# Transformer layer with a routed expert stage on one core: expert blocks from within the last attention step, routing in half blocks, second bias by one product into the residual

## The chip, the cores and the metric

One core of one Trainium2 chip runs the whole layer. The metric is the device time of one execution in microseconds (us). Engines run their own instruction streams in order and meet at semaphores: PE (matmul), DVE (vector), ACT (scalar), POOL (GpSimd), SP (issues the direct DMAs). POOL issues the indirect DMAs (gather and scatter by rows).

## The reference

All in fp32, x is (4, 512, 128), 16 heads of 8, 8 experts of width 512, two experts a token:

```python
x = x + attention(layernorm(x), qw, kw, vw, ow)        # causal, softmax, no biases
z = layernorm(x)
logits = z @ Wg + bg
top 2 of 8 experts, their two shares by softmax
h = z @ W1[e] + b1[e]                                  # (tokens, 512) per expert
a = gelu(h) for even e, silu(h) for odd e
y = a @ W2[e] + b2[e]                                  # (tokens, 128)
x = x + share_1 * y[expert_1] + share_2 * y[expert_2]
```

## The kernel before

Attention runs in 16 steps (4 batches x 4 groups of 4 heads), each cut into 12 slots. `plan(n)` lists the events of step n slot by slot, and every engine walks the same list (`MAIN`) and does its part of each event. In a slot: scores of step n+2 (PE L487, row maxima by DVE L819), scores less the maximum, transposed, of step n (PE L504, exp by ACT L660, the causal cut by POOL L1172), and the product with V of step n-1 (PE L517, copied out by ACT L666). `PER_BATCH` puts the work of a whole batch into slots of that list: (name, offset in steps, slot, parts). For each batch that is: layer norm 1, projections, output projection, layer norm 2, the gate, and the routing. Routing is a chain of small DVE instructions on 128x32 or less: `choose` (13 steps: the two largest logits), `masks`, `rank` (PE counts tokens in front of each token by expert), `place` (row number of each token), `spread` (POOL L1145: 8 indirect DMAs write the batch's rows, each with its token number, into `x_rows`, sorted by expert), `table` (from the counts: which 128-row block of `x_rows` is processed in which place), `share` (the two weights).

Blocks: each of 39 blocks is 128 rows of one expert. 17 are known to be full ahead of the last batch (9 after batch 1, 8 more after batch 2, `PHASES`), 22 follow from the last batch's table. After `MAIN` every engine loops over beats -1, 0, 1, ...; `TAIL[beat]` holds the events that are left of attention step 15 and of batch 3's norm and routing. In a beat each engine does, in this order:

- SP (`load_block`): waits until block s-4 has its bias and its row numbers are copied, then loads the block's rows and its W1 into ring buffers of 4, both on one semaphore.
- PE: TAIL events; `turn(beat+1)` (transpose, L588); `up(beat)` (4 products with W1, 8 matmuls, L596); `down(beat-3)` (8 matmuls, L607), which waits for gelu, multiply and for the `y` of the block two before it, since `ps_y` has two banks.
- ACT: TAIL events; `save_xt(beat+1)` (L701); `tanh(beat)` (L708); `gelu(beat-1)` (L713), which waits for `multiply(beat-1)`.
- DVE: TAIL events; `add_b1(beat)` (L1024); `address(beat)` (copies row numbers, L1053 or L1056); `multiply(beat-1)` (L1034); `save_y(beat-4)` (L1042: scale and b2 on the way from PSUM).
- POOL: TAIL events; `write_y(beat-4)` (L1153, indirect DMA of 128 rows to `y_rows`).

The b2 tile holds all experts' second bias in every partition. When SP has loaded block 14, it writes zeros (L454) behind the end of each expert's rows. After the last block the rows of `y_rows` are loaded batch by batch (L461), weighed by ACT (L734) and DVE (L1062, L1068) with the two shares, added to the residual `xs` and stored (L464). A token t*128+p of a batch lies in partition p, tile t.

## Time and profile before

| | |
|---|---|
| median of 3 runs | 343.58 us (342.08 to 344.41) |
| profiled execution | 343.29 us, of which 341.5 us from the first to the last instruction |
| mean granted PE clock | 0.934 of full |
| busy share of the span | PE 79%, DVE 75%, PE weight load 56%, ACT 54%, POOL 41% |
| DMA | 38.9 MB, mean 114 GB/s |

A line of the profile names engine, source line and tiles. Each time is a start within the span or a duration; a bracket behind a row of the timeline gives how long the engine sat idle before it and which instruction ended that.

### The profile page before, as it was taken

The numbers are of one execution on the slowest core, as the hardware profiler recorded it, in microseconds if no ns is written. First come the engines' busy times: TensorE is split into PE (matmuls) and PEld (weight loads), VectorE is DVE, ScalarE is ACT, GpSimd is POOL, SyncE is SP. The second block draws the span as 40 slices with busy tenths as digits, with TensorE's granted clock in tenths as the row PEclk, the third lists the DMA queues.
The fourth block names the chain that finished last, engine by engine and source line by source line (L and its number), as shares of the span: only waits on it lengthen the run. The fifth ranks groups of instructions, "written<-read, shape, count | busy, mean of one in ns | idle before, by whom it ended". The sixth has DMA issues, their size and how long they took to land.

```text
span 341.5 us, 6831 instructions
## 1 busy us (share of the span) xinstructions
PE 271.2 (79%) x1871; PEld 189.6 (56%) x1871; DVE 255.3 (75%) x999; ACT 186.0 (54%) x377; POOL 139.1 (41%) x188
## 2 busy tenths in 40 slices
PE   0169987999999998999889998569775999998600
PEld 0025644556565554656455534469774989988600
DVE  4959997788889987798987756176995777776516
ACT  1040585777866677666637755155553566665314
POOL 6910132222324267223682345513477344443610
PEclk9995899999999999999989989589998999999965
DMA  4245146133640235511210000635569557544156
GB/s 129 87 132 161 55 146 208 39 87 89 188 155 23 78 112 166 156 46 56 62 56 3 0 4 15 202 79 141 144 185 175 160 160 203 168 151 136 34 160 209
DMA packets 35989, 38.93 MB, mean 114 GB/s; under 512 B 6084, under 2 KB 23110, under 8 KB 35952
## 3 DMA queue, kind: packets, MB, share of 16 engines
q1 hardware_dynamic: 33680, 34.27, 35.2%
q0 software_dynamic: 2272, 4.22, 3.9%
q8 instruction: 16, 0.26, 0.3%
q14 instruction: 21, 0.17, 0.2%
HBM read 25.74 MB, written 13.06 MB: 114 GB/s over the span
## 4 chain that ended last, share of the span: by engine, by line
PE 37%; DVE 21%; issue 18%; POOL 10%; DMA 6%; ACT 3%; SPq 2%; POOLq 1%; DVEq 0%; ACTq 0%
PE banks L487 10%; POOL y_rows L1153 9%; PE banks L517 8%; DVE scratch L819 7%; PE banks L504 7%; DVE first_w L829 2%; PE banks L596 2%; POOL x_rows L1145 2%; PE banks L545 2%; PE banks L527 2%; PE banks L538 2%; PE banks L561 1%; DMA q_stack<-neg_max 1%; DMA k_planes<-k_lo 1%; PE banks L607 1%
## 5 line engine op out<-in xcount | busy, mean ns | idle before, releaser
L819 DVE CUSTOM_DVE_ANT_0 scratch<-banks,causal 128x128 bf16<-128x128 f32 (+3 forms) x256 | 113.1, 486 | 15.3 <-PE banks L487 14.9
L660 ACT ACTIVATE p_t<-banks 128x512 f32<-128x512 f32 (+1 forms) x176 | 91.0, 560 | 47.3 <-PE banks L504 45.5
L487 PE MATMUL banks<-k_stack,q_stack 128*128 128x256 f32 (+2 forms) x256 | 87.2, 394 | 10.7 <-DVE row_max L819 6.9
L1172 POOL TENSOR_SCALAR_AFFINE_SELECT p_t<-p_t 128x512 f32<-128x512 f32 x64 | 41.3, 653 | 104.4 <-ACT p_t L660 104.2
L487 PEld LDWEIGHTS banks<-k_stack,q_stack 128*128 128x128 f32 x256 | 46.5, 202 | 41.7 <-DVE row_max L819 24.5
L504 PE MATMUL banks<-q_stack,k_stack 128*128 128x512 f32 (+1 forms) x176 | 67.1, 389 | 2.0 <-DMA q_stack<-neg_max 2.0
L1153 POOL DMA_INDIRECT y_rows<-y_s,to_s x39 | 38.2, 980 | 44.1 <-DVE y_s L1042 42.0
L607 PE MATMUL banks<-w_s,a_s 128*128 x312 | 44.4, 287 | 6.6 <-DVE y_s L1042 5.0
L517 PE MATMUL banks<-p_t,v_ones 128*32 128x128 f32 (+3 forms) x512 | 48.0, 451 | 1.6 <-ACT pv_s L666 0.9
L1024 DVE TENSOR_TENSOR h_s<-banks,b_s 128x512 f32<-128x512 f32 x39 | 27.0, 692 | 28.2 <-PE banks L596 26.8
L596 PE MATMUL banks<-xt_s,w_s 128*128 128x128 f32 x312 | 43.6, 285 | 2.4 <-ACT xt_s L701 2.4
L607 PEld LDWEIGHTS banks<-w_s,a_s 128*128 128x128 f32 x312 | 38.6, 195 | 10.7 <-issue 10.0
L708 ACT ACTIVATE t_s<-h_s 128x512 f32<-128x512 f32 x39 | 24.6, 631 | 32.2 <-DVE h_s L1024 32.1
L596 PEld LDWEIGHTS banks<-xt_s,w_s 128*128 128x128 f32 x312 | 40.2, 202 | 2.6 <-ACT xt_s L701 2.6
L504 PEld LDWEIGHTS banks<-q_stack,k_stack 128*128 128x128 f32 x176 | 33.5, 192 | 8.8 <-ACT p_t L660 3.4
L1145 POOL DMA_INDIRECT x_rows<-x2n,slots x32 | 31.6, 988 | 13.3 <-issue 8.8
L713 ACT ACTIVATE a_s<-h_s 128x512 f32 x39 | 24.6, 630 | 8.3 <-DVE a_s L1034 8.2
L1034 DVE SCALAR_TENSOR_TENSOR a_s<-t_s,h_s 128x512 f32<-128x512 f32 x39 | 26.7, 684 | 0.0
L517 PEld LDWEIGHTS banks<-p_t,v_ones 128*32 128x32 f32 x512 | 10.7, 108 | 21.8 <-issue 19.3
L819 DVE DVE_READ_ACCUMULATOR2_ANT row_max<- 128x1 f32 x256 | 21.2, 83 | 0.0
L588 PE MATMUL banks<-ident,x_s 128*128 128x128 f32 x39 | 11.7, 300 | 7.9 <-DMA w_s<-W 7.7
L538 PE MATMUL banks<-ident,xn 128*128 128x128 f32 x16 | 2.9, 311 | 15.3 <-DVE xn L803 15.3
(145 smaller groups left out, 292.6 us busy)
## 6 DMA issues: line engine op xcount, KB each, us to landing
w_s<-W SPq DMA_DIRECT2D x47, 256.0 KB, 2.8
k_stack<-k_planes SPq DMA_DIRECT2D x15, 256.0 KB
q_stack<-q_planes SPq DMA_DIRECT2D x60, 48.0 KB
x_s<-x_rows SPq DMA_DIRECT2D x39, 64.5 KB, 1.8
q_planes<-q_hi SPq DMA_DIRECT2D x8, 256.0 KB, 2.9
k_planes<-k_hi SPq DMA_DIRECT2D x8, 256.0 KB, 3.7
p_t<-y_rows SPq DMA_DIRECT2D x4, 512.0 KB, 5.5
q_planes<-q_lo SPq DMA_DIRECT2D x4, 256.0 KB, 3.1
```

The costliest lines, as they stand in the source:

```text
L487: last = nc.tensor.matmul(ps_scores[:, unit % RING, 2 * P * at:2 * P * at + width], q_stack[:, n % GROUPS, r, t * P:(t + 1) * P], k_stack[ ...
L504: nc.tensor.matmul(ps_shifted[:, unit % RING, 0:len(heads) * PT_WIDTH[j]], k_stack[:, n % GROUPS, j * P:(j + 1) * P], q_stack[:, n % GROUP ...
L517: last = nc.tensor.matmul(ps_pv[32 * r:32 * r + 32, j * P:SEQ], v_ones[:, j, R * (n % GROUPS) + r], p_t[:, n % 2, at:at + PT_WIDTH[j]], st ...
L596: last = nc.tensor.matmul(ps_h[:, s % 2, f * P:(f + 1) * P], w1_s[:, s % STAGED, f * P:(f + 1) * P], xt_s[:, s % 2], start=True, stop=True ...
L607: last = nc.tensor.matmul(ps_y[:, s % 2, 0:P], a_s[:, s % RING_A, 0, f * P:(f + 1) * P], w2_s[:, bass.ds(expert_of(at), 1), f].rearrange(" ...
L660: nc.scalar.activation(p_t[:, n % 2, at:at + size], ps_shifted[:, unit % RING, 0:size], ACT.Exp, scale=SCALE).then_inc(exp_done, 1)
L819: nc.vector.tensor_tensor_reduce(out=scratch[:, count % 4, 0:width], in0=ps_scores[:, unit % RING, 2 * P * at:2 * P * at + width], in1=cau ...
L1024: nc.vector.tensor_tensor(h_s[:, s % RING_A].rearrange("p (f t) -> p f t", f=FT), ps_h[:, s % 2].rearrange("p (f t) -> p f t", f=FT), b1_s ...
L1034: nc.vector.scalar_tensor_tensor(out=a_s[:, s % RING_A, 0], in0=t_s[:, s % 2], scalar=1.0, in1=h_s[:, s % RING_A], op0=ALU.add, op1=ALU.mu ...
L1145: nc.gpsimd.indirect_dma_start(x_rows, bass.IndirectOffsetOnAxis(ap=slots[:, c, t:t + 1], axis=0), x2n[:, c, t], None)\
L1153: nc.gpsimd.indirect_dma_start(y_rows, bass.IndirectOffsetOnAxis(ap=to_s[:, s % (2 * WRITES):s % (2 * WRITES) + 1], axis=0), y_s[:, s % WR ...
L1172: nc.gpsimd.affine_select(out=diag, in_=diag, compare_op=ALU.is_ge, fill=0.0, base=0, pattern=[[0, R], [1, P]], channel_multiplier=-1)\
```

## The change

- Slots: layer norm 2, gate and routing of batches 0 to 2 are listed 2 to 5 slots earlier; `spread` is cut into 8 single DMAs, of which 3 go into slots 3 to 5 and 5 into slot 8.
- `TAIL` has two places in a beat: (beat, 0) ahead of it as before, and (beat, 1), which on PE is between `up` and `down`, on DVE between `add_b1`/`address` and `multiply`, on ACT between `tanh` and `gelu`. Batch 3's routing runs from (3, 0) to (10, 1), where it ran in beats 2 to 12. Step 15's product with V moves behind `turn(0)`, its transposes behind `turn`/`up` of beat 0.
- The first 8 blocks wait for the table of batch 1 alone, no longer for that of batch 2 (`tables_for`).
- Rows have a ring of 12 and a semaphore of their own; the row load of block s waits until the results of block s-12 are written, the W1 load until `up(s-4)` is done. `turn` waits for rows alone.
- b2 leaves `save_y`, which becomes an ACT copy with a scale behind `gelu` in the beat. For each batch the two shares are laid out by expert (`bias`, 3 DVE instructions), transposed (PE, ACT) and multiplied with b2 in one product of 512 columns over 32 rows (`bias_project`), and DVE adds it to the residual.
- For the first 17 blocks the row numbers are no longer copied; `write_y` takes them from the rows' own tile.
- Token 4p+t lies in partition p, tile t. So loads and stores move longer pieces, and the two ACT copies that bring tokens in and out of that order (`xn_t` and `pv_s`) read or write every fourth element.

```diff
@@ -122,39 +123,50 @@
...
     ("k_project", -4, 8), ("v_project", 0, 10), ("attn_transpose", 5, 6), ("project", 5, 8),
-    ("ln2_stats", 5, 9, 0), ("ln2_stats", 5, 10, 1), ("ln2_stats", 5, 11, 2), ("ln2_stats", 6, 0, 3, 4),
-    ("ln2_power", 6, 0), ("ln2_normalise", 6, 2, 0, 1), ("ln2_normalise", 6, 3, 2), ("ln2_normalise", 6, 4, 3),
-    ("x2_transpose", 6, 6), ("gate", 6, 8), ("choose", 6, 9, 0), ("choose", 6, 10, 1, 2), ("choose", 6, 11, 3, 4),
-    ("choose", 7, 0, 5, 6), ("choose", 7, 1, 7, 8), ("choose", 7, 2, 9, 10), ("choose", 7, 3, 11, 12),
-    ("gap_power", 7, 3), ("masks", 7, 4), ("rank", 7, 6), ("place", 7, 7, 0, 1), ("place", 7, 8, 2, 3, 4),
-    ("spread", 7, 8), ("table", 7, 9, 0, 1, 2, 3), ("table", 7, 10, 4, 5, 6, 7, 8), ("table", 7, 11, 9, 10, 11),
-    ("share", 7, 11, 0, 1, 2),
+    ("ln2_stats", 5, 9, 0), ("ln2_stats", 5, 10, 1, 2), ("ln2_stats", 5, 11, 3, 4),
+    ("ln2_power", 5, 11), ("ln2_normalise", 6, 1, 0, 1), ("ln2_normalise", 6, 2, 2, 3),
+    ("x2_transpose", 6, 4), ("gate", 6, 6), ("choose", 6, 7, 0, 1), ("choose", 6, 8, 2, 3, 4),
+    ("choose", 6, 9, 5, 6, 7), ("choose", 6, 10, 8, 9, 10), ("choose", 6, 11, 11, 12),
+    ("gap_power", 6, 11), ("masks", 6, 11), ("rank", 7, 1), ("place", 7, 2, 0, 1), ("place", 7, 3, 2, 3, 4),
+    ("spread", 7, 3, 0), ("spread", 7, 4, 1), ("spread", 7, 5, 2), ("spread", 7, 8, 3, 4, 5, 6, 7),
+    ("table", 7, 4, 0, 1, 2, 3), ("table", 7, 5, 4, 5, 6, 7, 8), ("table", 7, 6, 9, 10, 11),
+    ("share", 7, 7, 0, 1, 2), ("bias", 7, 8, 0, 1), ("bias_transpose", 8, 2), ("bias_project", 8, 6),
...
 TAIL = {
-    -1: [("pv", S15, j) for j in range(TILES)] + [("out_transpose", S15 - 1, None), ("out_transpose", S15, None)],
-    0: [("attn_transpose", B3, None)],
-    1: [("project", B3, None)],
-    2: [("ln2_stats", B3, i) for i in range(TILES + 1)] + [("ln2_power", B3, None)],
-    3: [("ln2_normalise", B3, i) for i in range(TILES)],
-    4: [("x2_transpose", B3, None)],
-    5: [("gate", B3, None)],
-    6: [("choose", B3, i) for i in range(6)],
-    7: [("choose", B3, i) for i in range(6, 13)] + [("gap_power", B3, None), ("masks", B3, None)],
-    8: [("rank", B3, None)],
-    9: [("place", B3, i) for i in range(5)] + [("spread", B3, None)],
-    10: [("table", B3, i) for i in range(6)],
-    11: [("table", B3, i) for i in range(6, 10)],
-    12: [("table", B3, i) for i in range(10, 14)],
-    13: [("share", B3, i) for i in range(3)],
+    (-1, 1): [("pv", S15, j) for j in range(TILES)],
+    (0, 0): [("out_transpose", S15 - 1, None)],
+    (0, 1): [("out_transpose", S15, None)],
+    (1, 1): [("attn_transpose", B3, None)],
+    (2, 1): [("project", B3, None)],
+    (3, 0): [("ln2_stats", B3, i) for i in range(TILES + 1)] + [("ln2_power", B3, None)],
+    (4, 1): [("ln2_normalise", B3, i) for i in range(TILES)],
+    (5, 0): [("x2_transpose", B3, None)],
+    (5, 1): [("gate", B3, None)],
+    (6, 0): [("choose", B3, i) for i in range(5)],
+    (6, 1): [("choose", B3, i) for i in range(5, 10)],
+    (7, 0): [("choose", B3, i) for i in range(10, 13)] + [("gap_power", B3, None), ("masks", B3, None)],
+    (7, 1): [("rank", B3, None)],
+    (8, 0): [("place", B3, i) for i in range(5)] + [("spread", B3, i) for i in range(CHOICES * TILES)],
+    (8, 1): [("table", B3, i) for i in range(4)],
+    (9, 0): [("table", B3, i) for i in range(4, 7)],
+    (9, 1): [("table", B3, i) for i in range(7, 10)],
+    (10, 0): [("table", B3, i) for i in range(10, 12)],
+    (10, 1): [("table", B3, i) for i in range(12, 14)],
+    (12, 0): [("bias_transpose", B3 - 1, None)],
+    (13, 0): [("share", B3, i) for i in range(3)],
+    (14, 0): [("bias", B3, i) for i in range(2)],
+    (15, 0): [("bias_project", B3 - 1, None)],
+    (17, 0): [("bias_transpose", B3, None)],
+    (19, 0): [("bias_project", B3, None)],
...
@@ -254,17 +266,20 @@
...
-        x_s = sb("x_s", [P, STAGED, ROW])
+        x_s = sb("x_s", [P, X_RING, ROW])
-        b2_s = sb("b2_s", [P, EXPERTS, P])
+        b2_s = sb("b2_s", [TILES * EXPERTS, SEQ])
...
@@ -319,8 +336,10 @@
...
+        x_tiles = x.rearrange("b (p t) d -> p b t d", p=P)
+        out_tiles = out.rearrange("b (p t) d -> p b t d", p=P)
+        by_tile = lambda rows: rows.rearrange("p (q t) -> p t q", t=TILES)
+        tiled = lambda rows: rows.rearrange("p (t q) -> p t q", t=TILES)
...
@@ -340,7 +359,8 @@
...
-            return BATCHES - 1 if s >= EARLY_BLOCKS else BATCHES - 2
+            last = min(s + CHUNK, EARLY_BLOCKS if s < EARLY_BLOCKS else ALL_BLOCKS) - 1
+            return 1 + [last < end for _, end in PHASES].index(True)
...
@@ -410,21 +430,23 @@
...
                         sp.dma_start(b1_s[:, :, :], b1.rearrange("e p f -> p e f")).then_inc(experts_loaded, 16)
-                        sp.dma_start(b2_s[:, :, :].rearrange("p e d -> p (e d)"),
-                                     b2.rearrange("e d a -> a (e d)").to_broadcast([P, EXPERTS * P]))\
-                            .then_inc(experts_loaded, 16)
+                        sp.wait_ge(b2_cleared, 1)
+                        for t in range(TILES):
+                            sp.dma_start(b2_s[t * EXPERTS:(t + 1) * EXPERTS, t * P:(t + 1) * P],
+                                         b2.rearrange("e d a -> e (d a)")).then_inc(b2_loaded, 16)
...
+                if s >= X_RING:
+                    sp.wait_ge(y_written[(s - X_RING) % WRITES], 16 * ((s - X_RING) // WRITES + 1))
+                sp.dma_start(x_s[:, s % X_RING], x_rows[bass.ds(at * P, P)]).then_inc(x_staged[s % X_RING], 16)
                 if s >= STAGED:
-                    sp.wait_ge(biased, s - STAGED + 1)
-                    sp.wait_ge(to_ready, s - STAGED + 1)
-                sp.dma_start(x_s[:, s % STAGED], x_rows[bass.ds(at * P, P)]).then_inc(staged[s % STAGED], 16)
+                    sp.wait_ge(h_ready, s - STAGED + 1)
                 sp.dma_start(w1_s[:, s % STAGED], W1[bass.ds(expert_of(at), 1)].rearrange("a p f -> (a p) f"))\
-                    .then_inc(staged[s % STAGED], 16)
+                    .then_inc(w_staged[s % STAGED], 16)
...
@@ -568,6 +590,17 @@
...
                     last.then_inc(shared_filled, 1)
+                elif stage == "bias_transpose":
+                    shared(stage, n)
+                    pe.wait_ge(bias_ready, n + 1)
+                    nc.tensor.transpose(ps_shared[0:TILES * EXPERTS, 0:P], share_of[:, :].rearrange("p t e -> p (t e)"),
+                                        ident[:, :]).then_inc(shared_filled, 1)
+                elif stage == "bias_project":
+                    shared(stage, n)
+                    pe.wait_ge(shared_drained, drained("bias_transpose", n))
+                    pe.wait_ge(b2_loaded, 16 * TILES)
+                    nc.tensor.matmul(ps_shared, share_of_t[:, :], b2_s[:, :], start=True, stop=True)\
+                        .then_inc(shared_filled, 1)
...
@@ -582,14 +615,15 @@
...
+                pe.wait_ge(x_staged[s % X_RING], 16 * (s // X_RING + 1))
...
                     pe.wait_ge(xt_saved, s - 1)
...
+                nc.tensor.transpose(ps_xt[:, s % 2, 0:P], x_s[:, s % X_RING, 0:P], ident[:, :]).then_inc(xt_ready, 1)
...
                 pe.wait_ge(xt_saved, s + 1)
+                pe.wait_ge(w_staged[s % STAGED], 16 * (s // STAGED + 1))
...
@@ -614,15 +648,19 @@
...
             for beat in range(-1, ALL_BLOCKS + 3):
-                for event in TAIL.get(beat, ()):
+                for event in TAIL.get((beat, 0), ()):
...
                 if beat == -1:
+                    pe.wait_ge(max_done, NMAX * STEPS)
+                if beat == 0:
                     pe.wait_ge(exp_done, NSH * STEPS)
...
                     up(beat)
+                for event in TAIL.get((beat, 1), ()):
+                    attention(*event)
...
@@ -663,9 +701,9 @@
...
                         act.wait_ge(shared_filled, filled("out_transpose", n - 2))
-                    nc.scalar.activation(pv_s[:, n % 2], ps_pv, ACT.Copy).then_inc(pv_saved, 1)
+                    nc.scalar.activation(tiled(pv_s[:, n % 2]), by_tile(ps_pv), ACT.Copy).then_inc(pv_saved, 1)
                 elif stage == "x_transpose":
-                    from_shared(stage, n, xn_t[:, n % 2], ps_shared)
+                    from_shared(stage, n, by_tile(xn_t[:, n % 2]), tiled(ps_shared))
...
@@ -713,21 +756,34 @@
...
+            def save_y(s):
+                act.wait_ge(y_ready, s + 1)
+                if s >= WRITES:
+                    act.wait_ge(y_written[s % WRITES], 16 * (s // WRITES))
+                act.wait_ge(table_ready, 1 + [s < end for _, end in PHASES].index(True))
+                nc.scalar.activation(y_s[:, s % WRITES], ps_y[:, s % 2, 0:P], ACT.Copy, scale=scale_s[:, s:s + 1])\
+                    .then_inc(y_saved, 1)
...
-                for event in TAIL.get(beat, ()):
+                for event in TAIL.get((beat, 0), ()):
...
                     tanh(beat)
+                for event in TAIL.get((beat, 1), ()):
+                    attention(*event)
...
                     at.update(load_table(mybir.EngineType.Activation, beat - 1))
                     gelu(beat - 1, at[beat - 1])
+                if 0 <= beat - 4 < ALL_BLOCKS:
+                    save_y(beat - 4)
...
@@ -898,6 +954,22 @@
...
                         mark(nc.vector.tensor_tensor(shares[:, n, 1], gap_e, shares[:, n, 0], ALU.mult))
+                elif stage == "bias":
+                    written()
+                    if i == 0:
+                        for c, mask in ((0, first), (1, second)):
+                            last = nc.vector.tensor_tensor(weighted[:, c], mask, per_expert(shares[:, n, c]), ALU.mult)
+                        mark(last)
+                    else:
...
+                        nc.vector.tensor_tensor(share_of[:, :, :], weighted[:, 0], weighted[:, 1], ALU.add)\
+                            .then_inc(bias_ready, 1)
+                elif stage == "bias_project":
+                    dve.wait_ge(shared_filled, filled(stage, n))
+                    flat = xs[:, n].rearrange("p t d -> p (t d)")
+                    nc.vector.tensor_tensor(flat, ps_shared, flat, ALU.add).then_inc(shared_drained, 1)
...
@@ -1034,26 +1106,12 @@
...
-            def save_y(s, at):
...
+                i = s - EARLY_BLOCKS
+                dve.wait_ge(x_staged[s % X_RING], 16 * (s // X_RING + 1))
+                ids = x_s[:, s % X_RING, P:P + 1].bitcast(I32)
+                nc.vector.tensor_tensor(to_s[:, i:i + 1], ids, unused[:, i:i + 1], ALU.max).then_inc(to_ready, 1)
...
@@ -1070,21 +1128,22 @@
...
-                for event in TAIL.get(beat, ()):
+                for event in TAIL.get((beat, 0), ()):
...
                     add_b1(beat, at[beat])
-                    address(beat)
+                    if beat >= EARLY_BLOCKS:
+                        address(beat)
+                for event in TAIL.get((beat, 1), ()):
+                    attention(*event)
...
                     multiply(beat - 1)
-                if 0 <= beat - 4 < ALL_BLOCKS:
-                    save_y(beat - 4, at[beat - 4])
...
@@ -1133,25 +1192,31 @@
...
+                nc.gpsimd.memset(b2_s[:, :], 0.0).then_inc(b2_cleared, 1)
...
-            def spread(n):
...
+            def spread(n, i):
+                c, t = divmod(i, TILES)
+                if i == 0:
+                    pool.wait_ge(rows_ready, 2 * (n + 1))
+                    pool.wait_ge(slots_ready, n + 1)
+                nc.gpsimd.indirect_dma_start(
+                    x_rows, bass.IndirectOffsetOnAxis(ap=slots[:, c, t:t + 1], axis=0), x2n[:, c, t], None)\
+                    .then_inc(rows_spread[n], 16)
...
                 pool.wait_ge(y_saved, s + 1)
...
+                if s < EARLY_BLOCKS:
+                    to = x_s[:, s % X_RING, P:P + 1].bitcast(I32)
+                else:
+                    pool.wait_ge(to_ready, s - EARLY_BLOCKS + 1)
+                    to = to_s[:, s - EARLY_BLOCKS:s - EARLY_BLOCKS + 1]
                 nc.gpsimd.indirect_dma_start(
...
+                    y_rows, bass.IndirectOffsetOnAxis(ap=to, axis=0), y_s[:, s % WRITES],
...
```

## Rows read from the trace of the kernel before

**Rows 1.** Busy time by stretch: start and end, length, each engine's busy time, clock, DMA

```profile
168.60:182.80 14.20, 11.62 (x74) 7.21 (x68) 11.91 (x59) 7.28 (x14) 9.57 (x12) 0.88 0.13 39
...
270.20:316.50 46.30, 44.17 (x358) 41.16 (x357) 33.98 (x85) 29.99 (x64) 20.36 (x21) 1.00 0.58 165
```

**Rows 2.** Timeline of two beats, blocks 15 to 17, all engines

```profile
267.24 0.69 DVE L1024 TENSOR_TENSOR h_s<-banks,b_s 128x512 f32<-128x512 f32 x1 [1.01 <-PE banks L596]
...
267.96 0.63 ACT L708 ACTIVATE t_s<-h_s 128x512 f32<-128x512 f32 x1 [0.99 <-DVE h_s L1024]
...
268.50 0.35 DVE L1042 SCALAR_TENSOR_TENSOR y_s<-banks,scale_s,b_s 128x128 f32<-128x128 f32 x1
...
268.80 0.63 ACT L713 ACTIVATE a_s<-h_s 128x512 f32 x1 [0.21 <-DVE a_s L1034]
...
269.15 1.15 PE L607 MATMUL banks<-w_s,a_s 128*128 x8 [0.21 <-issue]
269.34 0.26 ACT L701 ACTIVATE xt_s<-banks 128x128 f32<-128x128 f32 x1
```

**Rows 3.** Timeline, PE alone: `up` of blocks 3, 6, 12, 15, 17, 38

```profile
229.42 1.16 PE L596 MATMUL banks<-xt_s,w_s 128*128 128x128 f32 x8 [2.45 <-ACT xt_s L701]
...
236.74 1.06 PE L596 MATMUL banks<-xt_s,w_s 128*128 128x128 f32 x8
...
253.00 1.06 PE L596 MATMUL banks<-xt_s,w_s 128*128 128x128 f32 x8
...
265.99 1.06 PE L596 MATMUL banks<-xt_s,w_s 128*128 128x128 f32 x8
...
270.25 1.06 PE L596 MATMUL banks<-xt_s,w_s 128*128 128x128 f32 x8
...
316.51 1.06 PE L596 MATMUL banks<-xt_s,w_s 128*128 128x128 f32 x8
```

**Rows 4.** Timeline, from attention into the first blocks

```profile
209.79 2.36 PE L517 MATMUL banks<-p_t,v_ones 128*32 128x512 f32 x32 [0.91 <-ACT pv_s L666]
...
212.21 0.60 ACT L666 ACTIVATE pv_s<-banks 128x512 f32<-128x512 f32 x1 [2.56 <-PE banks L517]
...
214.50 0.39 SPq L425 DMA_DIRECT2D x_s<-x_rows  x1
...
218.55 0.45 PE L588 MATMUL banks<-ident,x_s 128*128 128x128 f32 x1 [2.68 <-DMA w_s<-W]
```

**Rows 5.** DVE in stretches of TAIL work (`choose` first, `table` last)

```profile
237.62:238.99 1.37, 1.13 (x7) 1.00 0.43 101
...
254.66:256.85 2.19, 2.03 (x11) 1.00 0.82 190
sum 9.58, DVE 8.48; mean DVE 1.41
```

**Rows 6.** Timeline, POOL and SP around the spread and the zeros

```profile
247.78 1.19 POOL L1145 DMA_INDIRECT x_rows<-x2n,slots  x1 [0.80 <-DVE slots L927]
...
256.88 0.96 POOL L1145 DMA_INDIRECT x_rows<-x2n,slots  x1 [0.30 <-issue]
```

**Rows 7.** Timeline, SP and PE: zeros, then what PE waits for

```profile
252.72 4.03 SPq L454 DMA_DIRECT2D x_rows<-zeros  x8
...
262.29 0.40 PE L588 MATMUL banks<-ident,x_s 128*128 128x128 f32 x1 [2.35 <-DMA w_s<-W]
```

**Rows 8.** Groups by line: count, busy us, mean ns, idle before them

```profile
L734 ACT ACTIVATE p_t<-p_t,shares 128x128 f32<-128x128 f32 x16 | 5.1, 389 | 11.2 <-DMA p_t<-y_rows 11.2
...
L638 ACT ACTIVATE v_ones<-banks 128x512 f32<-128x512 f32 x4 | 4.3, 1080 | 0.6 <-PE banks L555 0.6
```

**Rows 9.** The chain of waits: start, us, what

```profile
85.00 0.87 PE banks L545 x2
```

**Rows 10.** Timeline of the end

```profile
327.34 2.03 SPq L461 DMA_DIRECT2D p_t<-y_rows  x4
...
338.08 0.69 DVE L1068 TENSOR_TENSOR xs<-xs,p_t 128x512 f32<-128x512 f32 x1
```

More of the change, by code:

```diff
@@ L55 @@
 STAGED = 4
+X_RING = 12
 OUT_OF_BOUNDS = float(1 << 20)
@@ L152 @@
+    (19, 0): [("bias_project", B3, None)],
 }
 MAIN = [e for n in range(FIRST_STEP, STEPS) for e in plan(n)]
-PLAN = MAIN + [e for l in sorted(TAIL) for e in TAIL[l]]
+PLAN = MAIN + [e for at in sorted(TAIL) for e in TAIL[at]]
 SHARED = ("max_transpose", "q_project", "k_project", "x2_transpose", "out_transpose", "attn_transpose",
-          "gate", "rank", "v_project", "project", "x_transpose")
+          "gate", "rank", "v_project", "project", "x_transpose", "bias_transpose", "bias_project")
 LN_USE = {(e[0][:3], e[1]): i + 1 for i, e in enumerate([e for e in PLAN if e[0] in ("ln1_power", "ln2_power")])}
@@ L306, in build @@
         table_ready = sem("table_ready")
-        experts_loaded = sem("experts_loaded")
-        staged = [sem(f"staged_{i}") for i in range(STAGED)]
+        experts_loaded, bias_ready = sem("experts_loaded"), sem("bias_ready")
+        b2_cleared, b2_loaded = sem("b2_cleared"), sem("b2_loaded")
+        x_staged = [sem(f"x_staged_{i}") for i in range(X_RING)]
+        w_staged = [sem(f"w_staged_{i}") for i in range(STAGED)]
         xt_ready, xt_saved = sem("xt_ready"), sem("xt_saved")
@@ L694, in attention @@
                     from_shared(stage, n, x2n_t[:, :], ps_shared)
+                elif stage == "bias_transpose":
+                    if n:
+                        act.wait_ge(shared_filled, filled("bias_project", n - 1))
+                    from_shared(stage, n, share_of_t[:, :], ps_shared[0:TILES * EXPERTS, 0:P])
             def save_xt(s):
@@ L718, in _ @@
             at = {}
-            for beat in range(-1, ALL_BLOCKS + 1):
-                for event in TAIL.get(beat, ()):
+            for beat in range(-1, ALL_BLOCKS + 4):
+                for event in TAIL.get((beat, 0), ()):
                     attention(*event)
@@ L1072, in _ @@
             at = {}
-            for beat in range(-1, ALL_BLOCKS + 4):
-                for event in TAIL.get(beat, ()):
+            for beat in range(-1, ALL_BLOCKS + 1):
+                for event in TAIL.get((beat, 0), ()):
                     attention(*event)
@@ L1190, in _ @@
             for beat in range(-1, ALL_BLOCKS + 4):
-                for event in TAIL.get(beat, ()):
+                for event in TAIL.get((beat, 0), ()):
+                    attention(*event)
+                for event in TAIL.get((beat, 1), ()):
                     attention(*event)
```

49 lines of the change are left out of this document (13 added, 36 removed).

## Prediction

> **What bounds the kernel now.** I read the busy time by stretch first, to part the run into attention (to 212 us), the handover to the blocks (to 229), the blocks beside batch 3's routing (to 270), the blocks alone (to 317) and the end. In the blocks alone PE is busy 44.2 of 46.3 us [rows 1], which looks like a bound by PE. The timeline says otherwise. `up(16)` and `down(14)` can follow each other at 0.9 us each, so a beat of PE work is 1.9 us; yet from `up(15)` at 265.99 to `up(17)` at 270.25 two beats take 4.26 us [rows 3]. What closes that loop can be walked through [rows 2]: `up(15)` ends 267.05; `add_b1` starts 267.24; `save_y(11)` on DVE starts 1.26 later at 268.50 and ends 268.85; `down(13)`, which needs that bank, starts 269.15, 0.30 later; `up(17)` follows 1.10 later. The sum is 1.06+0.19+1.26+0.35+0.30+1.10 = 4.26, the whole of it. So the blocks alone go at the pace of the saved y, 2.13 us a beat; small disturbances make it 46.26/21 = 2.20 on the mean [rows 3].
>
> Ahead of that stretch waits of other kinds end last: at 218.55 the first transpose waits 2.7 us for rows and W1 whose load SP began at 214.50, when batch 2's table was done [rows 4]; between `choose` and `table` DVE is full; at 262.29 PE waits 2.35 us for W1 loaded late behind 4.03 us of zeros [rows 7].
>
> **The start of the blocks.** SP's last duty in attention is long over when the table of batch 1 exists, so with the new rule the first four blocks lie loaded before attention ends. I keep the last PV products where they are, to 212.15 [rows 4]; then transposes 0.6, `turn(1)`, `up(0)` at 212.8, `up(1)` 214.4 behind a transpose, `up(2)` 216.1. The one table load of ACT (1.3 us) and the output projection fall in here as before, so `up(3)` comes at about 219.7, against 229.42 [rows 3]. From there layer norm, transpose and gate follow each other in beats 3 to 5.5, each waiting for the one before; walking them through with the durations of before gives `up(6)` at 229.0, against 236.74 [rows 3]: 7.7 us ahead. The cover is that PE has no gap, so that its clock stays at full; if it falls as before, 2 us go.
>
> **Save of y on ACT.** This takes 0.35 us from DVE in each beat [rows 2], which DVE alone would not notice, and puts the save behind `gelu`. The loop is then: `add_b1` 267.24, `tanh` 267.96, `gelu` 268.80 (it waits for `multiply`), and the next ACT instruction 0.54 behind the start of `gelu`, as `save_xt` at 269.34 shows [rows 2]. There the save starts. Its length no row shows. Nearest are 0.26 (same size from PSUM, no scale tile [rows 2]) and 0.39 (same size, scale tile, from SBUF [rows 8]); I take 0.36, nearer to the one with a scale tile. So y is saved at 269.70 instead of 268.85, and with the same 0.30 and 1.10 two beats take 5.11 us: 2.555 a beat, 2.52 where `address` is gone. The bounds of the save make that 2.50 and 2.57. PE queues `turn` and `up` behind the waiting `down`. The Trainium skill (ScalarE: Activation LUTs, What ACT_TABLE_LOAD costs) gives 186 ns + 0.833 ns a column and 93 ns for each operand that is a tile, 386 ns here; by it the beat would be 2.57.
>
> **Routing in half blocks.** What stands in (beat, 1) on DVE delays `multiply`, so `gelu`, the save and `down`, by its whole length. TAIL work of `choose` to `table` is 9.58 us of DVE in six stretches [rows 5], before over seven beats (6 to 12), now over five (6 to 10). Two beats with a half block of 1.1 us (6, 8, 10) take 5.05+1.1; from 8 to 10 DVE itself is full: 3.4 a beat (1.0 to 1.3 us twice, and 1.21 for the two remaining block instructions start to start). `up(6)` to `up(12)` comes to 6.1+6.8+6.1 = 19.0, against 253.00-236.74 = 16.3 [rows 3]. So `up(12)` is at 248.0, 5.0 ahead.
>
> **The zeros and the spread.** `up(12)` to `up(17)` took 17.25 us [rows 3], with the wait of [rows 7]. Now rows come ahead of W1, `turn` needs rows alone, and W1 of block 15, issued about 6 us behind `up(10)` and landing at most 4.7 us later as before (257.6 to 262.3), is wanted 11.4 behind it: just in time. POOL's eight spreads take 10 us from 247.78 [rows 6]; `write_y(4)` queues behind them and the row load of block 16 now waits for it, about 14 us behind beat 8, where 21 are to be had. Cost nothing; without that cover up to 3 us. So five beats of 2.52: `up(17)` at 260.6, 9.7 ahead.
>
> **The blocks alone.** 21 beats at 2.555 are 53.7, against 46.26: `up(38)` at 314.3. The two `bias_project` on PE stand between a `down` and the `up` of the same loop; a product of 512 columns takes 0.87 [rows 9], twice in odd beats, less the slack there: +1.2. `up(38)` at 315.5 against 316.51 [rows 3]: of the 9.7 us, 8.7 are given back.
>
> **The end.** From the last `up` to the last `write_y` the order on POOL decides, unchanged. Loads of y start at 327.34 and DVE's chain ends at 338.77 [rows 10]; longer pieces may bring the first landing and the last store forward a little: -0.4 (0 to -1.5).
>
> **Attention.** Bias for two batches: 3 small DVE instructions and an add of 0.69 (L1068 does such a one [rows 10]), 1.26 us of DVE, and 0.87+0.2 of PE, each in steps where both are near full: 0 to +2.5, I take half, +1.2. The permuted ACT copies: bounds 0.60 as now [rows 4] and 1.08, the copy into `v_ones` that skips elements [rows 8]. One is on the path at the start, +0.5; the 16 of `pv_s` have slack, since ACT is busy 7.3 of 14.2 us [rows 1]: 0 to 6. The dense table work that let PE starve in the stretch at 0.88 of the clock [rows 1] is spread wider: -1 (-2 to 0). Together +0.7. The memset on POOL and the b2 loads, smaller than before, lie beside attention: 0.
>
> **Sum.** -1.0 -0.4 +0.7 = -0.7 on 343.29, the profiled execution, which lies 0.3 below the median of the runs: 342.6. About 1% is what a measurement of this kernel tells from no change.
>
> **Rivals.** (A) The forecast, 62%: early start, then a slower beat; 339 to 346.5. (B) The save doesn't bind, 17%: if ACT reached it no later than DVE did, or `down` waited for gelu later still, the beat would stay at 2.2. Then the stretch from beat 6 loses 2.0+1.8+7.4 us of what I added: 331.5. Against it speaks that `gelu(b-1)` stands ahead of the save in ACT's order and waits for DVE; for it, that I know the register work ahead of `down` only by the 0.30. (C) Slower, 14%: the copies with a stride of four elements. All 20 at 1.08 are +9.7 us of ACT; between exps that PE's ring of three banks waits for, two thirds would show: 349. It decides once the copy is longer than ACT's wait ahead of the next exp. The Trainium skill (SBUF — State Buffer, Door 1: The DMA port swizzle) says that SBUF is accessed in lines of 16 bytes and PSUM in lines of 8, and that each access to a new line pays; every element here is in a line of its own, which speaks for C. (D) The start doesn't move, 7%: the first blocks held up by something else (x rows, or ACT's queue), the slower beat stays: +6, 349.
>
> **How the numbers follow.** Faster by over 1% is below 340.1: all of B and a fifth of A, 0.32. Slower by over 1%, above 347: C and D and a little of A, 0.24. Within: 0.44. The range leaves out the far side of B and of C: 333 to 349; A's own is 339 to 346.5. The likeliest is 342.6.
>
> **What the profile will show.** Right: `up(0)` near 213 with no wait for a DMA; in the blocks alone a beat of 2.5 to 2.6, PE's `down` released by the ACT save; no wait for W1 near block 15; beats of 3.0 to 3.4 between `choose` and `table`. Wrong: a beat of 2.1 to 2.2 (B), `pv_s` near 1.1 us with longer attention steps (C), or a first `turn` after 215 (D).

## The result and the profile after

The changed kernel takes 363.62 us (median of 4 runs, 362.85 to 364.11), the kernel before 344.0 us (4 runs, 342.08 to 344.97). The ratio is 1.0579, 95% interval 1.052 to 1.0637: slower, and outside the range of the prediction. The profiled execution took 363.69 us, its span is 361.9 us against 341.5. A single execution of the kernel before lay anywhere from 341 to 347 us, so I read differences of whole profiles only where they are above 2 us. Some executions of one kernel are over 1.5% longer than its shortest; the ratios leave them out.

I part both spans at three marks of PE: the first and the last `max_transpose`, `up(0)` and `up(38)`. The `up` of block 0 is at 220.23 before. In us:

| part | before | after | difference |
|---|---|---|---|
| start to the first `max_transpose` | 33.97 | 32.14 | -1.8 |
| first to last `max_transpose` (15 attention steps) | 161.2 | 179.9 | +18.7 |
| last `max_transpose` to `up(0)` | 25.1 | 21.05 | -4.0 |
| `up(0)` to `up(38)` | 96.3 | 103.9 | +7.6 |
| `up(38)` to the end | 25.0 | 25.0 | 0 |

The steps between two `max_transpose` were 6.6, 12.4, 10.7, 8.9, 9.3, 12.4, 10.5, 10.9, 10.3, 13.5, 10.5, 10.9, 11.4, 13.2 and 9.6 us before. After, three stand out: the eighth takes 17.0 instead of 10.9, the twelfth 18.0 instead of 10.9, the thirteenth 18.0 instead of 11.4. The steps are counted from the first `max_transpose`. Those three hold 19.8 us. (The start, unchanged by the edit, lay between 30.5 and 34.9 us in the profiles below, so its -1.8 is scatter.) Their busy times, with the columns of [rows 1] (length; busy time and count of PE, PE weight load, DVE, ACT, POOL; granted clock; DMA share; GB/s); the third line answers to its first row:

```profile
101.60:118.70 17.10, 13.88 (x86) 8.80 (x83) 12.71 (x58) 7.15 (x14) 4.97 (x9) 0.80 0.16 44
155.00:173.00 18.00, 14.88 (x87) 9.48 (x83) 12.64 (x58) 7.28 (x14) 4.96 (x9) 0.72 0.10 27
173.00:191.00 18.00, 13.34 (x67) 6.66 (x67) 13.66 (x62) 7.01 (x14) 10.44 (x12) 0.72 0.20 56
```

The granted clock is 0.72 to 0.80 on the mean, and DVE, which is busy 12.7 us in the first two, was busy 9.8 us in the same two steps of the kernel before (10.9 us each): these steps got more DVE work. PE in the two stretches with the layer norm's transpose, and then with the table (timeline, PE; in brackets the idle time ahead and who ended it):

```profile
105.91 0.66 PE L560 MATMUL banks<-ident,x2n 128*128 128x128 f32 x4 [2.82 <-DVE attn L918]
...
154.95 0.28 PE L517 MATMUL banks<-ident,row_max 128*16 128x128 f32 x1
155.84 0.60 PE L549 MATMUL banks<-ident,pv_s 128*128 128x128 f32 x4
...
159.25 1.12 PE L560 MATMUL banks<-ident,x2n 128*128 128x128 f32 x4 [2.81 <-DVE attn L918]
...
177.82 0.49 PE L509 MATMUL banks<-k_stack,q_stack 128*128 128x512 f32 x1 [1.29 <-DVE row_max L875]
179.62 0.79 PE L509 MATMUL banks<-k_stack,q_stack 128*128 128x256 f32 x2 [0.95 <-DVE row_max L875]
182.81 0.69 PE L509 MATMUL banks<-k_stack,q_stack 128*128 128x384 f32 x1 [1.97 <-DVE row_max L875]
```

L517 is `max_transpose`, L509 the scores whose bank waits for the row maximum on DVE (L875), L549 `out_transpose` of step n-2, L560 `x2_transpose`. Both write the one shared PSUM bank. Both now stand in slot 4 of their step, one right behind the other, so PE waits until DVE has drained the first. DVE comes to that late, behind what stands ahead of it in its own order:

```profile
156.60 0.98 DVE L859 TENSOR_SCALAR x2n<-xs,moments,rstd 128x128 f32<-128x128 f32 x2
...
158.06 0.55 DVE L875 CUSTOM_DVE_ANT_0 scratch<-banks,causal 128x384 bf16<-128x384 f32 x1
...
158.82 0.37 DVE L918 TENSOR_TENSOR attn<-banks,rsum 128x128 f32<-128x128 f32 x1
```

Behind the pause the clock falls (windows of 2 us, same columns):

```profile
155.00:157.00 2.00, 1.44 (x14) 1.16 (x10) 2.00 (x7) 1.14 (x3) 1.12 (x3) 1.00 0.03 8
157.00:159.00 2.00, 0.00 (x0) 0.00 (x0) 1.97 (x10) 0.00 (x0) 0.96 (x3) 0.83 0.00 0
159.00:161.00 2.00, 1.75 (x6) 1.25 (x6) 0.37 (x2) 0.54 (x1) 0.00 (x0) 0.50 0.00 0
...
165.00:167.00 2.00, 2.00 (x12) 0.97 (x13) 1.52 (x7) 0.68 (x2) 0.46 (x1) 0.50 0.06 12
167.00:169.00 2.00, 2.00 (x7) 1.75 (x8) 1.86 (x11) 1.35 (x3) 0.17 (x1) 0.61 0.58 130
169.00:171.00 2.00, 2.00 (x14) 0.76 (x12) 1.91 (x11) 1.34 (x3) 0.24 (x1) 1.00 0.23 87
```

From 159 to 167 PE is nearly full and the clock granted is 0.50, which is 1.2 instead of 2.4 GHz. Four microseconds of full-speed work lie in those eight. It would be wrong, though, to add 2.8 of pause and 4 of clock to the 7 us that the step grew by. The runs below show the eighth step with the same pause at full clock (15.1 us instead of 17.0) and with hardly a pause at full clock (14.0), against 10.9 before: half of its growth is there without either.

In the blocks alone the two beats that answer to [rows 2] are these:

```profile
294.07 1.06 PE L630 MATMUL banks<-xt_s,w_s 128*128 128x128 f32 x8
...
295.32 0.69 DVE L1096 TENSOR_TENSOR h_s<-banks,b_s 128x512 f32<-128x512 f32 x1 [1.84 <-PE banks L630]
...
296.04 0.63 ACT L751 ACTIVATE t_s<-h_s 128x512 f32<-128x512 f32 x1 [1.30 <-DVE h_s L1096]
296.89 0.63 ACT L756 ACTIVATE a_s<-h_s 128x512 f32 x1 [0.21 <-DVE a_s L1106]
...
297.42 0.35 ACT L765 ACTIVATE y_s<-banks,scale_s 128x128 f32<-128x128 f32 x1
...
298.10 1.15 PE L641 MATMUL banks<-w_s,a_s 128*128 x8 [1.07 <-ACT y_s L765]
...
299.20 1.06 PE L630 MATMUL banks<-xt_s,w_s 128*128 128x128 f32 x8
```

`up`, `add_b1`, `tanh`, `gelu`, save of y, `down`, `up`: 5.13 us for two beats, against 4.26 before. This is the loop of the prediction.

### The profile page after: what moved, and what is told of

It is laid out like the page before. It is cut to its first block, busy times and chain, and to the rows that moved or that the text cites. A ratio compares the mean times of both kernels' runs of the same rounds, so it can differ in the third digit from the quotient of the medians.

```text
span 361.9 us, 6796 instructions
## 1 busy us (share of the span) xinstructions
PE 282.8 (78%) x1883; PEld 192.7 (53%) x1883; DVE 250.9 (69%) x959; ACT 199.3 (55%) x420; POOL 143.7 (40%) x189
## 4 chain that ended last, share of the span: by engine, by line
PE 51%; DVE 20%; issue 9%; DMA 7%; ACT 5%; SPq 3%; POOL 2%; DVEq 1%; ACTq 0%; POOLq 0%
PE banks L509 13%; PE banks L539 8%; PE banks L526 8%; PE banks L641 6%; PE banks L630 5%; DVE scratch L875 5%; DMA x_s<-x_rows 2%; POOL y_rows L1218 2%; PE banks L567 2%; DMA p_t<-y_rows 2%; PE banks L560 2%; PE banks L589 2%; DVE xn L859 1%; DMA k_planes<-k_lo 1%; PE banks L583 1%
## 5 line engine op out<-in xcount | busy, mean ns | idle before, releaser
L875 DVE CUSTOM_DVE_ANT_0 scratch<-banks,causal 128x128 bf16<-128x128 f32 (+3 forms) x256 | 113.4, 486 | 27.3 <-PE banks L509 26.5
L509 PE MATMUL banks<-k_stack,q_stack 128*128 128x256 f32 (+2 forms) x256 | 90.6, 408 | 11.0 <-DVE row_max L875 7.2
L509 PEld LDWEIGHTS banks<-k_stack,q_stack 128*128 128x128 f32 x256 | 49.0, 212 | 46.2 <-DVE row_max L875 27.1
L526 PE MATMUL banks<-q_stack,k_stack 128*128 128x512 f32 (+1 forms) x176 | 70.6, 409 | 0.9 <-DMA q_stack<-neg_max 0.8
L539 PE MATMUL banks<-p_t,v_ones 128*32 128x128 f32 (+3 forms) x512 | 50.4, 469 | 1.7 <-ACT pv_s L704 0.9
L630 PE MATMUL banks<-xt_s,w_s 128*128 128x128 f32 x312 | 41.3, 275 | 0.9 <-ACT xt_s L744 0.9
L526 PEld LDWEIGHTS banks<-q_stack,k_stack 128*128 128x128 f32 x176 | 35.6, 205 | 8.0 <-ACT p_t L698 4.5
L630 PEld LDWEIGHTS banks<-xt_s,w_s 128*128 128x128 f32 x312 | 38.0, 192 | 1.2 <-ACT xt_s L744 1.2
L1218 POOL DMA_INDIRECT y_rows<-y_s,to_s x22 | 24.3, 1105 | 26.9 <-DVE to_s L1114 15.6
L1218 POOL DMA_INDIRECT y_rows<-y_s,x_s x17 | 17.6, 1036 | 21.8 <-ACT y_s L765 20.1
L875 DVE DVE_READ_ACCUMULATOR2_ANT row_max<- 128x1 f32 x256 | 21.2, 83 | 0.0
L1226 POOL TENSOR_TENSOR rstd<-var_eps,minus_half 128x4 f32<-128x4 f32 x8 | 8.2, 1028 | 21.0 <-DVE var_eps L849 21.0
```

Of the source, the lines that this page charges most:

```text
L509: last = nc.tensor.matmul(ps_scores[:, unit % RING, 2 * P * at:2 * P * at + width], q_stack[:, n % GROUPS, r, t * P:(t + 1) * P], k_stack[ ...
L526: nc.tensor.matmul(ps_shifted[:, unit % RING, 0:len(heads) * PT_WIDTH[j]], k_stack[:, n % GROUPS, j * P:(j + 1) * P], q_stack[:, n % GROUP ...
L539: last = nc.tensor.matmul(ps_pv[32 * r:32 * r + 32, j * P:SEQ], v_ones[:, j, R * (n % GROUPS) + r], p_t[:, n % 2, at:at + PT_WIDTH[j]], st ...
L630: last = nc.tensor.matmul(ps_h[:, s % 2, f * P:(f + 1) * P], w1_s[:, s % STAGED, f * P:(f + 1) * P], xt_s[:, s % 2], start=True, stop=True ...
L875: nc.vector.tensor_tensor_reduce(out=scratch[:, count % 4, 0:width], in0=ps_scores[:, unit % RING, 2 * P * at:2 * P * at + width], in1=cau ...
L1218: nc.gpsimd.indirect_dma_start(y_rows, bass.IndirectOffsetOnAxis(ap=to, axis=0), y_s[:, s % WRITES], None, bounds_check=last_row, oob_is_e ...
```

## The experiments

The causes to tell apart: **the slots** (the shared bank in slot 4, and the table, share and bias work packed into slots 4 to 8), **the loop** over the saved y, and **the half blocks** (routing work between `add_b1` and `multiply`). The kernel before was timed beside each, at 341.37 us (the first four), 343.79 (the next four) and 342.34 (the last two).

**x2_transpose one slot later**

```diff
-    ("x2_transpose", 6, 4), ("gate", 6, 6),
+    ("x2_transpose", 6, 5), ("gate", 6, 6),
```

> Theory S (the shared PSUM bank): in slot 4 of steps 6, 10 and 14 the x2 transpose of a batch stands right behind the out_transpose of the same slot, which DVE must read out of the one shared bank first; PE waits 2.1 to 2.8 us there, then runs some 8 us at half clock. One slot later DVE has read it: steps 6 and 10 fall from 17.1 and 18.0 us to 11 to 12, step 14 loses 3 us, 363.6 comes to 349 to 352. Step 11, which has no such transpose, stays at 18. Theory D (dense DVE work: choose and table in fewer slots starve PE of read-out scores): the place of one transpose changes nothing, 361 to 364.

Measured 357.3 us, ratio 1.0469 (1.0332 to 1.0607); the interval overlaps that of the changed kernel, so it is the steps that show the gain. I expected 349 to 352 us and missed it. The eighth and twelfth step take 14.4 us instead of 17.0 and 18.0, the thirteenth 16.8. The wait ahead of L560 more than halves, to 1.26 us at 105.37, and DVE L918 still ends it. The two steps are equally long, though the mean clock is 0.88 in the eighth and 1.00 in the twelfth; DVE is busy 12.4 us in each. So neither the wait nor the clock explains what is left above 10.9.

**Table, share and bias in the late slots**

```diff
-    ("rank", 7, 1), ("place", 7, 2, 0, 1), ("place", 7, 3, 2, 3, 4), ...
-    ("table", 7, 4, 0, 1, 2, 3), ("table", 7, 5, 4, 5, 6, 7, 8), ("table", 7, 6, 9, 10, 11),
-    ("share", 7, 7, 0, 1, 2), ("bias", 7, 8, 0, 1), ...
+    ("rank", 7, 6), ("place", 7, 7, 0, 1), ("place", 7, 8, 2, 3, 4), ...
+    ("table", 7, 9, 0, 1, 2, 3), ("table", 7, 10, 4, 5, 6, 7, 8), ("table", 7, 11, 9, 10, 11),
+    ("share", 7, 11, 0, 1, 2), ("bias", 7, 11, 0, 1), ...
```

> Rank, place, spread, table, share and bias of batches 0 to 2 back in slots 6 to 11 of their step, the transpose still in slot 4. Theory S: steps 6 and 10 stay at 17 to 18 us; only step 11 can change, from 18.0 to 11 or 12, and the first block's start hardly: 356 to 358. Theory D: most of the 20 us go, 345 to 350.

`spread` goes back to slot 8 whole.

Measured 354.3 us, ratio 1.0381 (1.0334 to 1.0429), between the two forecasts. The thirteenth step falls from 18.0 to 13.4. The eighth (14.1) and twelfth (15.6) stay long, with the same wait of 2.81 us ahead of the transpose; but I had forecast 17 to 18 if the bank were the cause, and they lose 3.0 and 2.4 us. What left them is `rank` and the first part of `place`, which stood in slots 1 and 2 of the next step, ahead of the `max_transpose` that I count to: DVE is busy 11.6 us in them instead of 12.7.

**The save of y ahead of gelu**

```diff
-                if 0 <= beat - 1 < ALL_BLOCKS:
-                    gelu(beat - 1, at[beat - 1])
                 if 0 <= beat - 4 < ALL_BLOCKS:
                     save_y(beat - 4)
+                if 0 <= beat - 1 < ALL_BLOCKS:
+                    gelu(beat - 1, at[beat - 1])
```

> ACT saves y between tanh and gelu. Theory L (the loop over the saved y sets the beat): y is saved at 0.63 behind the start of tanh, so two beats take 1.06+0.19+0.72+0.53+0.35+0.33+1.10 = 4.3 us instead of 5.13, and the blocks alone go at 2.15 to 2.2 a beat: 363.6 falls by 26 beats of 0.38, to 353 to 354. Rival P (the longer beat is PE's own, from the split waits for rows and W1 or the bias products): the beat stays at 2.56, 363 to 364.

Measured 352.98 us, the middle of two runs that lie 2% apart (349.46, whose profile this is, and 356.5). `up(0)` to `up(38)` is 93.8 us instead of 103.9, and the beat 2.15 where nothing disturbs it (2.20 on the mean of the last 21, as before). That stretch, 10.1 us, is the price of the place of the save here. Another 3.4 us of the difference lie in attention, which this edit does not touch: with the same wait of 2.81 us the eighth step is 15.1 us long, not 17.0, and the clock stays at 1.00 in all of it.

**The save of y back on DVE**

```diff
-                if 0 <= beat - 4 < ALL_BLOCKS:
-                    save_y(beat - 4)
...
                     multiply(beat - 1)
+                if 0 <= beat - 4 < ALL_BLOCKS:
+                    save_y(beat - 4)
```

The first place is ACT's loop, the second DVE's, where the save is a `tensor_scalar` with the scale.

> y saved by DVE at the end of the beat as in the kernel before, but as a product with the scale alone. Theory L: the beat of the blocks alone is that of before, 2.15 to 2.2, and the stretch from choose to table grows by up to 5 x 0.26: 353 to 355. Rival P: 363 to 364.

Measured 352.71 us (350.03 and 355.39, whose profile this is): `up(0)` to `up(38)` 95.3 us, beat 2.15, attention as in the changed kernel. Between these two runs of each kernel the engine of the save makes no difference that shows; its place in the order does.

**The slots of before, y ahead of gelu**

```diff
-    ("x2_transpose", 6, 4), ("gate", 6, 6), ("choose", 6, 7, 0, 1), ...
-    ("rank", 7, 1), ... ("share", 7, 7, 0, 1, 2), ("bias", 7, 8, 0, 1), ...
+    ("x2_transpose", 6, 6), ("gate", 6, 8), ("choose", 6, 9, 0), ...
+    ("rank", 7, 6), ... ("share", 7, 11, 0, 1, 2), ("bias", 7, 11, 0, 1), ...
```

with every slot of layer norm and routing between them as before, `bias_transpose` and `bias_project` as in the change, and the edit of the save of y above.

> The changed kernel with the slots of the kernel before (bias in slot 11 of step 7) and y saved between tanh and gelu. Theories S and L together: attention as before (162 us from the first max_transpose to the last), the handover 17 to 18 us as in the changed kernel less its stall, the blocks 94 us as with the early save: 331 to 334, 2 to 3% faster than the kernel before. If the stall of attention has another source than the slots, 345 or more.

Measured 333.81 us, ratio 0.9674 (0.9596 to 0.9753): faster than the kernel before. In what follows this is the combined kernel. The eighth and the twelfth step are 10.9 us again (the row is the twelfth), with PE near full, DVE at 9.85 us and the clock at 1.00 throughout. In the blocks alone one of the 21 `down` waits for the save (0.54 us at 303.41), where in the changed kernel every second one does:

```profile
151.02:161.97 10.95, 10.37 (x80) 6.45 (x77) 9.85 (x49) 6.88 (x14) 3.92 (x7) 1.00 0.16 45
```

```profile
291.56 0.35 ACT L764 ACTIVATE y_s<-banks,scale_s 128x128 f32<-128x128 f32 x1
291.88 0.63 ACT L755 ACTIVATE a_s<-h_s 128x512 f32 x1
...
292.21 1.15 PE L640 MATMUL banks<-w_s,a_s 128*128 x8
```

The save ends at 291.91; `up` ends at 292.18, and `down` follows it without a gap.

**The slots of before alone**

The edit of the slots from the kernel just told, without the edit of the save:

```diff
-    ("x2_transpose", 6, 4), ("gate", 6, 6), ("choose", 6, 7, 0, 1), ...
+    ("x2_transpose", 6, 6), ("gate", 6, 8), ("choose", 6, 9, 0), ...
```

> The slots of the kernel before alone, y still saved behind gelu. Theory S (with the table's part of it): attention 162 us instead of 179.9, handover 18 instead of 21, blocks unchanged at 104: 341 to 344. If the slots are not the cause: 358 or more.

Measured 345.71 us (8 runs), ratio 1.0052 (1.0001 to 1.0102); I expected 341 to 344. From 275 to 305 us the beat is 2.55 and `down` waits 0.39 us for the save in each. The difference to the changed kernel is the price of the slots, 17.9 us; the difference to the kernel just told is the price of the save behind `gelu`, 11.9 us (13.3 by `up(0)` to `up(38)` in the two profiles).

**Routing in whole beats**

```diff
 # DVE, on top of "slots of before, y ahead of gelu"
                 for event in TAIL.get((beat, 0), ()):
                     attention(*event)
+                for event in TAIL.get((beat, 1), ()) if beat >= 6 else ():
+                    attention(*event)
                 ...
-                for event in TAIL.get((beat, 1), ()):
+                for event in TAIL.get((beat, 1), ()) if beat < 6 else ():
```

> As the combined kernel, but from beat 6 on DVE does the second half's routing ahead of add_b1 instead of between add_b1 and multiply. Theory H (a half block ahead of multiply delays gelu and y by its length): its price moves to add_b1, which is as much on the loop when DVE is full; beats 6 to 10 stay at 3.0 to 3.3: within 1.5 us of the combined kernel. If the place between add_b1 and multiply costs by itself, 3 us faster.

Measured 332.27 us, ratio 0.9638 (0.9564 to 0.9712). Inside the interval of the same kernel without the edit: no difference is shown, so the place of DVE's routing between `add_b1` and `multiply` explains nothing of the loss. That PE and ACT have half blocks too was not undone by any run.

**The first blocks wait for the table of batch 2**

```diff
-            last = min(s + CHUNK, EARLY_BLOCKS if s < EARLY_BLOCKS else ALL_BLOCKS) - 1
-            return 1 + [last < end for _, end in PHASES].index(True)
+            return BATCHES - 1 if s >= EARLY_BLOCKS else BATCHES - 2
```

> As the combined kernel, but the first eight blocks wait for batch 2's table again. In the combined kernel that table is done two slots ahead of the end of attention, so the first transpose waits 2 to 3 us for rows, and PE falls to half clock: 5 to 8 us slower than the combined kernel. If the early start gives nothing, the same time.

Measured 340.08 us (8 runs), ratio 0.9863 (0.9817 to 0.991). So the early start is worth 6.3 us in this kernel. Its absence is seen at once (timeline, PE), in a wait of 7.8 us where I expected 2 to 3:

```profile
217.68 0.45 PE L619 MATMUL banks<-ident,x_s 128*128 128x128 f32 x1 [7.79 <-DMA x_s<-x_rows]
...
222.98 1.06 PE L628 MATMUL banks<-xt_s,w_s 128*128 128x128 f32 x8
```

The same `up(0)` stands at 214.35 with the early start. The kernel before waited 2.68 us at this place [rows 4]. Here step 15's product with V stands behind the `turn` that waits (PE does it from 218.06 to 222.46, at half clock), where it stood ahead of it before. So a part of the 6.3 us can be the price of that order in a late start; no run parts the two.

**x2_transpose two slots later, the table left early**

```diff
-    ("x2_transpose", 6, 4), ("gate", 6, 6), ("choose", 6, 7, 0, 1), ("choose", 6, 8, 2, 3, 4),
+    ("x2_transpose", 6, 6), ("gate", 6, 7), ("choose", 6, 8, 0, 1, 2, 3, 4),
```

> The changed kernel with one edit in the slots: the second layer norm's transpose from slot 4 to 6 of its step and the gate from 6 to 7 (choose starts in slot 8); the table stays in slots 2 to 8 of the next step. Two-cause theory (shared bank, and table work packed densely): the wait ahead of the transpose falls below 0.5 us, the steps that begin with it come down from 17.0 and 18.0 to 10.9 and 11.4 us, the handover loses its 2 us, but the step of the table after batch 2 stays near 17 to 18 us; all in all 15 to 16 us off the changed kernel, 348 to 350. One-cause theory (the shared bank alone starves PE, and the table step suffers only by what it inherits): the table step comes down to 13.8 too, 344. If the wait moves with the transpose, since out_transpose is drained later than its slot says: 360 and more.

Measured 353.78 us, ratio 1.0342 (1.0302 to 1.0382). The wait ahead of the transpose is all but gone, and the thirteenth step still takes 17.6 us with its own starving and its own half clock:

```profile
105.30 0.66 PE L560 MATMUL banks<-ident,x2n 128*128 128x128 f32 x4 [0.32 <-DVE attn L918]
...
175.24 0.69 PE L509 MATMUL banks<-k_stack,q_stack 128*128 128x384 f32 x1 [2.46 <-DVE row_max L875]
```

```profile
173.00:175.00 2.00, 0.00 (x0) 0.00 (x0) 1.68 (x8) 0.42 (x1) 1.53 (x3) 0.69 0.06 21
175.00:177.00 2.00, 1.72 (x4) 1.00 (x4) 1.90 (x13) 0.60 (x1) 1.70 (x2) 0.50 0.22 70
```

So the bank is not the only cause. By ratio the two edits are worth 2.4% (transpose two slots later, 1.0579 to 1.0342) and 2.0% (table late, to 1.0381); all slots together are 5.3% (to 1.0052). I expected 348 to 350 us and missed it: the eighth and twelfth step fell to 14.0 and 14.1 us, not to 10.9 and 11.4, with the clock at 1.00 throughout. The eighth step in the kernel before, this kernel, the early save and the changed kernel:

```profile
104.74:115.67 10.93, 10.36 (x80) 6.45 (x76) 9.84 (x49) 6.93 (x14) 3.90 (x7) 1.00 0.24 68
101.01:115.03 14.02, 11.68 (x86) 6.55 (x83) 12.34 (x58) 7.17 (x14) 4.93 (x9) 1.00 0.19 53
101.31:116.39 15.08, 11.06 (x85) 6.48 (x81) 12.51 (x58) 7.17 (x14) 4.97 (x9) 1.00 0.17 49
101.62:118.67 17.05, 13.82 (x86) 8.76 (x83) 12.69 (x58) 7.15 (x14) 4.95 (x9) 0.80 0.16 44
```

The second has hardly a wait ahead of the transpose, the third the wait of 2.81 us, the fourth the wait and the half clock. Read one below the other, the 6.1 us are some 3 us that need neither, 1 us of wait and 2 us of clock. The 3 us go with DVE's work: 58 instructions and 12.3 us instead of 49 and 9.8, more than a step of 10.9 us can hold. That is an inference from these rows; that `rank` and `place` moved out make the step shorter at the same wait was seen above.

**The second bias left out**

```diff
-    ("share", 7, 11, 0, 1, 2), ("bias", 7, 11, 0, 1), ("bias_transpose", 8, 2), ("bias_project", 8, 6),
+    ("share", 7, 11, 0, 1, 2),
```

on top of "slots of before, y ahead of gelu", and the five bias entries of TAIL removed too.

> The slots of before with y saved ahead of gelu, and the second bias left out altogether (its weighted masks, transposes, products and adds; the output lacks that term). If the bias costs what the prediction said, 1.2 us in attention and 1.2 in the blocks: 2.4 us below the same kernel with it, 331.4. If it costs what the steps show (13.8 against 11.4 and 14.4 against 13.5 in the steps that draw it): 3.3 in attention and 1 in the blocks, 329.5. If it hides beside other work: 333.8, no difference.

Measured 328.52 us, ratio 0.9587 (0.9542 to 0.9631), on another chip than the kernel with the bias (0.9674): 3.0 us by the ratios, whose intervals overlap, 5.3 by the medians. So the size rests on the steps of one profile each. The 15 attention steps take 158.45 us against 163.06, and four differ: the ninth (10.3 against 10.9), tenth (13.5, 14.4), thirteenth (11.4, 13.8) and fourteenth (11.9, 12.6). The blocks take 92.9 against 94.3. Of the three forecasts the one read from the steps (329.5) comes nearest.

## Why the prediction was wrong, step by step

**Attention: this step failed.** It forecast +0.7 and lies, with the start, at +16.8 by the last `max_transpose`. The term at fault is the one that took the new slots for a gain ("the dense table work ... is spread wider: -1"). What the runs put in its place: the change moves nearly everything of the second layer norm and the routing two to five slots earlier, among other work of the same slots. Three things come of it, and I walked none. The steps with the transpose got 2.9 us more of DVE work, the transpose met the drain of the shared bank, and the table work was packed. The bank conflict could be seen ahead of the run: `out_transpose` stands in slot 4, `x2_transpose` was put into slot 4, and both are in the list of stages that share one bank. In the kernel before the transpose stood two slots further on. I costed only the operations that were added, and for a moved one never asked what is now its neighbour, nor what the step it enters already holds. The slots cost 17.9 us together; the prediction had -1 (-2 to 0). How the 17.9 us divide among the three is only roughly known. And the table work was not spread wider but packed: three `table` entries, `share` and `bias` in slots 4 to 8, beside the drain of `out_transpose` in slot 4.

**The clock.** The prediction guarded against a fall at the handover, at 2 us. It fell there (0.50 from 217 to 223 us), and in attention too, behind the waits for the shared bank and in the table step. There its price is what an eighth step of 17.0 us has over one of 15.1 with the same wait and the clock at 1.00: 1.9 us. That is less than the half clock takes from PE's work there, since PE has idle time later in the step even at full clock (busy 11.06 of 15.08 us). In the first experiment steps with and without a fall of the clock were equally long.

**The bias in attention** was sized at +1.2 and is 4.6 us by one profile each, of which 2.4 lie in the thirteenth step. There it stands where DVE is full (12.97 of 13.76 us busy in the thirteenth step with the slots of before and y ahead of gelu), so nothing hides it. The two products in the blocks were sized at 1.2; the profiles differ by 1.4, which is small against their scatter.

**The start of the blocks** was right in its mechanism: no `turn` of the first blocks waits for a DMA. I forecast `up(6)` 7.7 us ahead, counted from the last `max_transpose`. With the slots of before and y ahead of gelu it came 34.2 us behind that mark, in the kernel before 41.6: 7.4 ahead. In the changed kernel it came 38.1 behind, because the third stall, 2.12 us at 215.46 on the same bank, and its half clock sit in the handover.

**The save of y on ACT** was right: beat pair 5.13 us against the 5.11 forecast, the save 0.351 on the mean against 0.36. The Trainium skill (ScalarE: Activation LUTs, What ACT_TABLE_LOAD costs) gives 386 ns for that instruction, an estimate; the trace shows 351. Its price, 10.1 us by the stretch of the blocks in one pair of kernels and 11.9 by the medians of the other, is about what separates my forecast from rival B (342.6 - 331.5 = 11.1).

**Routing in half blocks, the zeros, the end.** `up(6)` to `up(12)` took 18.5 us, forecast 19.0; `up(17)` to `up(38)` 54.2, forecast 54.9 with the bias. `up(12)` to `up(17)` took 14.0, forecast 12.6. There is no wait for W1 near block 15, but two for rows, which the prediction put at nothing: `turn(15)` waits 0.56 us at 274.28 for rows whose load SP began at 268.72, behind 4.00 us of zeros, and `turn(17)` 0.63 us at 280.16, behind the loads that SP took up again at 275.13. Together that is 1.2 us, where the stretch is 1.4 longer than forecast. The end stayed at 25.0, forecast -0.4.

**The rivals.** A's mechanism (early start, then a slower beat) came true and its sum didn't. B (the save doesn't bind) is refuted for this kernel, but is what the combined kernel is: 333.8 against B's 331.5. C is refuted where it counted: the 16 strided `pv_s` take 598 ns, as before. Its longer copy did come for the four `xn_t`, 1105 ns instead of 605. D is refuted: `up(0)` comes 21.05 us behind the last `max_transpose` instead of 25.1, and no `turn` ahead of it waits for a DMA. Two readings of the prediction were off without changing the result: all of B and a fifth of A are 0.29, not 0.32; and the 9.58 us of [rows 5] are the length of the stretches, in which DVE is busy 8.48. The true reason for "slower" was none of the four, and the 24% for slower lay on causes that did not occur. With the two faults mended, the slots and the place of the save, the change makes the kernel 3.3% faster.

## What to carry to other kernels

When a hand-written plan moves a step, walk its new slot: list every operation there that uses the same PSUM bank or buffer, who drains it, and what stands ahead of that drain in its engine's order. Then add up what each engine has to do in the step: one that is 90% busy takes no further work for nothing. The clock can fall behind a stall, but what that costs depends on whether PE or another engine is the full one there. A release (here the save of a PSUM bank) belongs ahead of the long operation that waits for another engine, on whichever engine it runs.
